# Attention outputs packed before the division, with their sums, and divided once per half of the heads

**Profiler page.** The page is one execution under the profiler, slowest core; times in us unless marked ns, Lnnn a source line. Parts: engine busy times, 40 slices in busy tenths (PEclk is TensorE's granted clock), DMA queues, the critical chain, the costliest instruction groups (busy, mean ns, idle before and its releaser), DMA issues. The chain is left out here.

```text
span 1858.4 us, 25370 instructions
## 1 busy us (share of the span) xinstructions
PE 1341.5 (72%) x9073; PEld 699.1 (38%) x9073; DVE 1253.6 (67%) x3124; ACT 679.0 (37%) x820; POOL 526.3 (28%) x388
## 2 busy tenths in 40 slices
PE   2676867777677786778876664545447998999996
PEld 2432611112311113325554443323324556655565
DVE  8567388884788856675537466996997875434443
ACT  0243125666156673244423241331332211334431
POOL 6344025001030003332306452763762700000000
PEclk9765769999789997658996766556557999799998
DMA  5422601000500003311043613003003200000000
GB/s 174 117 59 53 138 10 55 7 7 9 114 4 7 7 7 84 83 34 31 1 91 80 137 31 74 1 9 71 1 10 111 80 1 12 1 1 12 12 13 12
DMA packets 57854, 81.71 MB, mean 44 GB/s; under 512 B 18557, under 2 KB 29058, under 8 KB 57474
## 3 DMA queue, kind: packets, MB, share of 16 engines
q1 hardware_dynamic: 43906, 55.09, 11.6%
q10 hardware_dynamic: 10272, 13.47, 4.1%
q0 software_dynamic: 3552, 11.54, 2.1%
HBM read 52.05 MB, written 17.25 MB: 37 GB/s over the span
## 5 line engine op out<-in xcount | busy, mean ns | idle before, releaser
L1041 ACT ACTIVATE area<-psum 128x1024 f32<-128x1024 f32 (+1 forms) x352 | 346.0, 1028 | 371.8 <-PE psum L707 312.9
L1324 DVE TENSOR_REDUCE mhalves<-psum 128x2 f16<-128x1024 f32 x256 | 307.0, 1224 | 37.9 <-PE psum L653 32.2
L734 PE MATMUL psum<-area,vs 128*32 128x512 f32 (+1 forms) x1408 | 232.2, 740 | 9.9 <-ACT area L1041 5.3
L707 PE MATMUL psum<-qs,ks 49*128 49x512 f16 (+1 forms) x640 | 139.4, 447 | 67.2 <-DVE mhalves L1324 25.5
L1660 POOL TENSOR_SCALAR vare<-mv 128x8 f32<-128x8 f32 x16 | 4.0, 248 | 588.5 <-DVE mv L1277 524.9
L653 PE MATMUL psum<-ks,qs 49*128 49x512 f16 x512 | 108.4, 423 | 74.1 <-ACT area L1041 49.6
L518 PE MATMUL psum<-ht,wm 128*128 128x512 f16 x576 | 133.4, 394 | 14.3 <-ACT area L1065 8.4
L695 PE MATMUL psum<-identf,vs 128*77 128x128 f32 x256 | 63.7, 428 | 99.1 <-POOL vs L1724 99.1
L707 PEld LDWEIGHTS psum<-qs,ks 49*128 49x128 f16 (+1 forms) x640 | 32.0, 104 | 260.6 <-issue 117.2
L1696 POOL MEMSET qs<- 1x4096 uint32 x10 | 35.0, 3504 | 329.0 <-PE psum L707 312.2
L1326 DVE TENSOR_REDUCE m<-psum 128x8 f16<-128x616 f32 (+1 forms) x96 | 88.2, 934 | 47.7 <-PE psum L661 46.9
(11 more groups left out here) (207 smaller groups left out, 2428.9 us busy)
## 6 DMA issues: line engine op xcount, KB each, us to landing
scratch<-area SPq DMA_DIRECT2D x28, 512.0 KB, 5.3
ht<-onorm SPq DMA_DIRECT2D x288, 32.0 KB, 2.0
qs<-scratch SPq DMA_DIRECT2D x60, 128.0 KB, 4.1
qs<-scratch ACTq DMA_DIRECT2D x60, 128.0 KB, 4.4
ks<-scratch SPq DMA_DIRECT2D x24, 128.0 KB, 4.0
ks<-scratch ACTq DMA_DIRECT2D x24, 128.0 KB, 6.7
stage<-in_L_xcond_w_m_dram POOLq DMA_DIRECT2D x12, 256.0 KB, 3.4
stage<-in_L_xcond_e_w_dram POOLq DMA_DIRECT2D x12, 256.0 KB, 3.1
```

The costliest lines, as they stand in the source:

```text
L707: mm = pe.matmul(sl[k][0:nk, j * 512:(j + 1) * 512], ks[lo:lo + HALF, 2 * p + j, at_:at_ + nk], qs[lo:lo + HALF, p, qh * 512:(qh + 1) * 51 ...
L734: mm = pe.matmul(o[32 * c:32 * c + 32, :], vs[0:nk, vt, 2 * p + j, :], e[qh][0:nk, j, :], start=(kt == 0), stop=(kind != "self" or kt == T ...
L1041: act.activation(pr[0:nk, n % RP, :], src[0:nk, :], ACT.Exp, scale=SCALE).then_inc(free(("s", a, b, i)), 1)
L1324: dve.tensor_reduce(mhalves[:, p % 2, n, :, t:t + 1], src, AX.X, ALU.max, negate=True).then_inc(free(("p1", a, b, p, u)), 1)
```

**Old kernel.**

| what | value |
|---|---|
| time, median of 3 runs (lowest to highest) | 1864.25 us (1861.56 to 1865.25) |
| the profiled execution, its time and its span | 1860.17 us, 1858.4 us |
| TensorE matmul busy | 1341.5 us (72%) |
| VectorE busy | 1253.6 us (67%) |
| ScalarE busy | 679.0 us (37%) |
| GpSimd busy | 526.3 us (28%) |
| granted TensorE clock, mean | 0.802 |

**Task.**

```python
def _self_attn(h, w_qkv, b_qkv, w_so, b_so):          # layer 2; layers 0 and 1 have cross and full self-attention
    qkv = jnp.roll(h @ w_qkv + b_qkv, -SHIFT, axis=1)  # windows of 128 of the 1024 rows
    ...
    scores = jnp.einsum('bnqhd,bnkhd->bnhqk', q, k) / jnp.sqrt(jnp.float32(D)).astype(h.dtype)
    attn = jax.nn.softmax(scores, axis=-1)
    o = jnp.einsum('bnhqk,bnkhd->bnqhd', attn, v).reshape(B, L, C)
    o = jnp.roll(o, SHIFT, axis=1)
    return o @ w_so + b_so
...
x = _L0_xcond_ref(...)   # cross-attention to 77 context rows:                        x0
x = _L1_xcond_ref(...)   # self-attention, cross-attention, MLP with gelu:            s1, x1, m1
x = _L2_xcond_ref(...)   # window attention, top-16 cross-attention, SwiGLU MLP:      w2, t2, m2
x = _L3_xcond_ref(...)   # three experts with a router and a gate:                    moe
```

**Modification.** VectorE no longer normalizes pair by pair. ScalarE copies the 128 x 512 output block from PSUM to `onorm` as it is. SyncE's queue packs the 16 output rows of each head to `ht` as before, and ScalarE's queue sends 16 rows from partition 32c + 16 on, the sums, to the same rows of a second array: for the first half of the heads the other batch's part of `ht`, for the second half the 1,024 columns of `area` that held the transposed block. Those are four transfers per pair, six in the window attention. When a half of the heads (four pairs) has landed, VectorE takes the reciprocal of the 128 x 1024 sums in place and multiplies `ht` by it: the first half inside the call (at the ninth step of the fifth pair in self-attention, behind all maxima in the others), the second at the head of `post`. The output product waits for that second division; the layer norm of the next batch waits for the first one, since it overwrites the array that held the sums.

```diff
@@ -264,7 +264,7 @@
         hid32 = onorm[:].rearrange("p (r n) -> p r n", r=2)
         st = area[:, 0:2048].bitcast(F16).rearrange("p (r s n) -> p r s n", r=2, s=2)
         pr = area[:, 0:RP * L].rearrange("p (r n) -> p r n", r=RP)
-        turned = area[:, 7168:8192]
+        sums = area[:, 7168:8192]
         hid = area[:, :].bitcast(F16).rearrange("p (r s k n) -> p r s k n", r=2, s=2, k=8)
         cx = area[0:S, 4096:4608].rearrange("p (b c) -> p b c", b=B)
         cxn = area[0:S, 4608:5632].rearrange("p (v b c) -> p v b c", v=2, b=B)
@@ -389,6 +389,19 @@
                     else:
                         dst = ks[:].rearrange("p (a two) n -> p a two n", two=2)[lo:lo + D, 4 * m:4 * m + 4, par, 0:n]
                     eng.dma_start(dst, src).then_inc(sem(name), mark(name, a, b, by=16))
+
+        def sums_of(b, c):
+
+            return ht[:, 1 - b, 0, :] if c == 0 else sums
+
+        def update_left(a, b):
+
+            if b:
+                return (a, b - 1, 1)
+            i = calls.index((a, b))
+            if not i:
+                return None
+            return ("m1", B - 1, 1) if a == "w2" else (*calls[i - 1], 1)
 
         def call_before(a, b):
             i = calls.index((a, b))
@@ -749,8 +762,7 @@
 
                 wo = att_views(a)[2]
                 pe.wait_ge(sem("ld_" + a), at("ld_" + a, "all"))
-                for g in range(2):
-                    pe.wait_ge(sem(f"pack{g}"), at(f"pack{g}", a, b, HP - 2 + g))
+                pe.wait_ge(sem("scaled"), at("scaled", a, b, 1))
                 for g in range(2):
                     k = open_slot(pe, ("post", a, b, g))
                     for t in range(4):
@@ -976,6 +988,9 @@
                     src = filled(act, ("ln", i, b, c))
                     n = ln_calls.index(("ln", i, b))
                     tmp = tmp32_of(i, b, c)
+                    attn_before = [s[1:] for s in sched[:sched.index(("turn", i, b))] if s[0] == "attn"]
+                    if attn_before and c == 0:
+                        act.wait_ge(sem("scaled"), at("scaled", *attn_before[-1], 0))
                     if n:
                         emptied(act, (*ln_calls[n - 1], c))
                     body_before = sched[sched.index(("turn", i, b)) - 1]
@@ -1021,6 +1036,36 @@
                     act.wait_ge(sem("topd"), at("topd", a, b, n // 2, n % 2))
                     act.activation(top_p[n % 4], top_p[n % 4], ACT.Exp, scale=SCALE).then_inc(sem("tope"), mark("tope", a, b, n // 2, n % 2))
 
+                def out_copy(p):
+
+                    act.wait_ge(sem("pv"), at("pv", a, b, (p + 1) * per - 1))
+                    gn = group_no[(a, b, p)]
+                    if p == 0 and update_left(a, b):
+                        act.wait_ge(sem("xu"), at("xu", *update_left(a, b)))
+                    if gn > 1:
+                        before = next(k for k, v in group_no.items() if v == gn - 2)
+                        act.wait_ge(sem(f"pack{p % 2}"), at(f"pack{p % 2}", *before))
+                        act.wait_ge(sem(f"sums{p % 2}"), at(f"sums{p % 2}", *before))
+                    act.activation(onorm[:, (p % 2) * 512:(p % 2) * 512 + 512], sl[2 + 2 * (p % 2)][:, 0:512], ACT.Identity
+                                   ).then_inc(free(("o", a, b, p)), 1)
+
+                def sums_out(p):
+
+                    emptied(act, ("o", a, b, p))
+                    if p == 0 and update_left(a, b):
+                        filled(act, ("post", *update_left(a, b)))
+                    total = sums_of(b, p // 4)
+                    for c in range(4):
+                        qh, j = divmod(c, 2)
+                        row, lo, to = D * ((2 * p + j) % 8), (p % 2) * 512, qh * 512
+                        cuts = ((to, 0, 512),)
+                        if kind == "win":
+                            cuts = ((to + SHIFT, 0, 512),) if qh == 0 else ((to + SHIFT, 0, 512 - SHIFT), (0, 512 - SHIFT, SHIFT))
+                        for dst, src, n in cuts:
+                            act.dma_start(total[row:row + D, dst:dst + n], onorm[32 * c + D:32 * c + 2 * D, lo + src:lo + src + n]
+                                          ).then_inc(sem(f"sums{p % 2}"), mark(f"sums{p % 2}", a, b, p, by=16))
+
+                per = len(steps_of(kind)) // HP
                 if kind == "top":
                     top_side(start)
                 for i in range(len(steps_of(kind))):
@@ -1039,6 +1084,20 @@
                             top_exp(2 * HP - 1)
                     else:
                         act.activation(pr[0:nk, n % RP, :], src[0:nk, :], ACT.Exp, scale=SCALE).then_inc(free(("s", a, b, i)), 1)
+                    if per == 2 and i >= 4 and i % 2:
+                        out_copy(i // 2 - 2)
+                    elif per == 2 and i >= 6:
+                        sums_out(i // 2 - 3)
+                    elif per > 2 and i >= per and i % per == 3:
+                        out_copy(i // per - 1)
+                    elif per > 2 and i >= per and i % per == 4:
+                        sums_out(i // per - 1)
+                if per == 2:
+                    out_copy(HP - 2)
+                    sums_out(HP - 3)
+                out_copy(HP - 1)
+                for p in (HP - 2, HP - 1) if per == 2 else (HP - 1,):
+                    sums_out(p)
 
             def mlp(m, b, lowering):
                 if lowering:
@@ -1049,7 +1108,7 @@
                         filled(act, ("post", m, b - 1, r))
                     elif r == 0 and calls_before_mlp(m):
                         dve_done = calls_before_mlp(m)
-                        act.wait_ge(sem("on"), at("on", *dve_done, HP - 1))
+                        act.wait_ge(sem("scaled"), at("scaled", *dve_done, 1))
                     for j in range(4 if m == "m1" else 8):
                         src = filled(act, ("up", m, b, r, j))
                         for n in range(2 if m == "m1" else 1):
@@ -1374,26 +1433,6 @@
                         else:
                             maxima(t[1], t[2]) if t[0] == "p1" else turned_out(t[1])
 
-                def normalize(p, part):
-
-
-                    gn = group_no[(a, b, p)]
-                    tv = turned[:, (p % 2) * 512:(p % 2) * 512 + 512]
-                    if part:
-                        if gn > 1:
-                            pb = group_key(gn - 2)
-                            dve.wait_ge(sem(f"pack{p % 2}"), at(f"pack{p % 2}", *pb))
-                        dve.transpose(onorm[:, (p % 2) * 512:(p % 2) * 512 + 512], tv).then_inc(sem("on"), mark("on", a, b, p))
-                        return
-                    dve.wait_ge(sem("pv"), at("pv", a, b, (p + 1) * per - 1))
-                    if gn > 1:
-                        dve.wait_ge(sem("on"), gn - 1)
-                    dve.transpose(tv, sl[2 + 2 * (p % 2)][:, 0:512]).then_inc(free(("o", a, b, p)), 1)
-                    emptied(dve, ("o", a, b, p))
-                    tq = tv.rearrange("p (q d) -> p q d", d=32)
-                    linked(dve.reciprocal(rec[:, 0:16], tq[:, :, D]))
-                    linked(dve.tensor_tensor(tq[:, :, 0:D], tq[:, :, 0:D], rec[:, 0:16].unsqueeze(2).to_broadcast([P, 16, D]), ALU.mult))
-
                 side(start)
                 if norms_ahead:
                     ln(*norms_ahead.pop())
@@ -1401,16 +1440,18 @@
                 per = len(steps) // HP
                 for i, (p, qh, kt) in enumerate(steps):
                     side(ahead[i])
-                    if per == 2 and i >= 4:
-                        normalize(p - 2, i % 2)
-                    elif per > 2 and p and i % per in (2, 3):
-                        normalize(p - 1, i % per - 2)
-                for q in (HP - 2, HP - 1) if per == 2 else (HP - 1,):
-                    for part in range(2):
-                        normalize(q, part)
-
-            def group_key(n):
-                return next(k for k, v in group_no.items() if v == n)
+                    if per > 2 and p == HP // 2 and i % per == 8:
+                        divide(a, b, 0)
+                if per == 2:
+                    divide(a, b, 0)
+
+            def divide(a, b, c):
+
+                for g in range(2):
+                    dve.wait_ge(sem(f"pack{g}"), at(f"pack{g}", a, b, HP // 2 * (c + 1) - 2 + g))
+                    dve.wait_ge(sem(f"sums{g}"), at(f"sums{g}", a, b, HP // 2 * (c + 1) - 2 + g))
+                linked(dve.reciprocal(sums_of(b, c), sums_of(b, c)))
+                dve.tensor_tensor(ht[:, b, c, :], ht[:, b, c, :], sums_of(b, c), ALU.mult).then_inc(sem("scaled"), mark("scaled", a, b, c))
 
             added = []
             norms_ahead = []
@@ -1435,6 +1476,7 @@
                     dve.tensor_tensor(xs, tmp, xs, ALU.add).then_inc(sem("xu"), mark("xu", s, b, r))
 
             def post(a, b):
+                divide(a, b, 1)
                 for g in range(2):
                     update(a, b, g, ATT[a]["gate"])
 
@@ -1820,7 +1862,9 @@
 
                 def pack(p):
 
```

(4 more changed lines are left out.)

**Predicted.** No single engine fills the span: VectorE, ScalarE and TensorE hand three PSUM slots round, working in series between calls. 78 + 12 + 30 - 28 = 92 us slower, said as 80 for hiding behind transfers: 1945 us, range 1880 to 2005.

**Effect.** Slower: a run takes 10.6% more time than it did.

The changed kernel took 2061.73 us (median of 4 runs, 2051.07 to 2065.91) against 1863.13 us for the kernel before beside it: ratio 1.1056, 95% interval 1.101 to 1.1103. It is 199 us slower; the profiled execution's span grew from 1858.4 to 2062.8 us. VectorE's busy time fell only from 1253.6 to 1233.1 us, ScalarE's rose from 679.0 to 717.1 us (without the issues), the mean granted TensorE clock went from 0.802 to 0.773.

What follows compares the result with a forecast made beforehand.

Steps and rivals of the forecast that it cites:

- the seams: Between calls, the second division stands between the next projection's splits and the output product: 6 to 11 us at ten places, 78 us.
- The price of the wide reciprocal: On VectorE, 6.25 ns an element drawn on to 1,024 columns: about 6.5 us, so 7.7 us a division with the multiply.
- The rival: On VectorE, the wide reciprocal costs no more than 1.2 us: 137 us relieved, about 1835 us; chance of faster 0.15.
- ScalarE's tail: From a call's last exponential to the next layer norm: no term; copy and issues were priced only per pair, 5.1 us.
- The cross and window passes: In six cross and window calls, ScalarE's copy and four issues per pair, partly hidden by maxima: 5 us each, 30 us.
- The self calls: First division stops the maxima inside two calls: 6 us each, 12 us; 2.32 us VectorE against 3.1 us ScalarE about even.
- The top-16 calls: Two calls bound by VectorE lose six normalizations of 2.32 us each: 28 us back.

**Why the prediction had the direction right and the size wrong.**

Two steps of the sum failed: the seams between calls were put at 78 us and cost 124, and the time ScalarE takes at the end of a call was put at nothing and cost 51. The main cause of the 199 us is the place of the second division: it stands in VectorE's program between the splits of the next projection and the update, and the output product waits for it. That stage, the seam, grew from 20.1 to 144.1 us in ten calls. Leaving those divisions out alone brought the time from 2061.7 to 1983.5 us; moving them ahead of the splits, with the same work, brought it to 1992.4 us. The other 46 us at the seams I put down to the output product, which used to run under the splits; no run brought these back alone. The second cause is what ScalarE has to issue: without the transfers of the sums the kernel took 1975.1 us, and the seams stayed as they were.

- **The price of the wide reciprocal: right.** The prediction drew the step of 6.25 ns an element between 8 and 16 elements on to 1,024 and got 6.5 us; it took 6.55 us. The rival, that it would cost the 1.2 us of other operations of that width, fell with this row. VectorE saved 20.5 us of busy time where 31 were reckoned: the 186 us of the normalization were added up row by row, but instructions that follow each other overlap, and with all of it and the divisions left out busy time fell by 173.4 us. The Trainium skill ("VectorE: DVE Perf Modes", First, the fixed hardware budget) says that the reciprocal is an iterative divide with a repeat count of 8. It gives no time there; in this trace the reciprocal took 6.55 us where a multiply of the same size took 1.22 us.
- **The seams: the mis-sized term.** "6 to 11 us at each of ten seams, 78 us" was 12.4 us each, 124 us. The division was counted, the output product behind it too low: before, it ran under the splits at no cost, and now its first half, about 5.5 us, lies bare between the division and the update. Moving the sum from 92 to 80 us, for what should hide behind transfers, was sound: the starts of the calls gave 14 us back, since the next queries had landed by then (in the second cross call TensorE waited 3.27 us for them before, and not at all in the changed kernel).
- **ScalarE's tail: left out of the sum.** After the last exponential of a call the copies and the issues of the last pairs stand ahead of the next layer norm on the same engine. That cost 51 us in ten calls, the largest error of all (the seams were 46 us off); without the transfers 34 us of it vanished. The prediction priced the issues as a slower pace inside the calls and did not ask what follows them in ScalarE's program.
- **The cross and window passes: right in size.** 30 us were said, for the copy and the issues of each pair; the six passes, each from a call's first to its last exponential, grew by 31.8 us, and without the transfers of the sums they were shorter than before.
- **The self calls: too low.** The first division was to cost 6 us in each and the rest to come out even; the passes grew by 13.8 and 15.9 us. The division stalls TensorE for 7.3 us in each, and without the transfers of the sums the two passes were 8.7 us shorter together, so the trade of VectorE's normalization for ScalarE's issues was a loss. About 6 us of the growth are not assigned, no more than such a pass differs between two runs: the first took 200.7 us, and 206.0 us with the second division left out, which stands behind it.
- **The top-16 calls: half.** 28 us back were said, six normalizations in each call; their passes shrank by 14.4 us. Only some four of the eight normalizations stood ahead of the last selection in VectorE's program, the others fell where it had finished.
- **What the relief was worth.** Taking the normalization off VectorE with nothing but the copy put in its place gained 20 us, 1841.5 against 1861.9 us, of 173 us of busy time. Most of VectorE's work there had hidden behind other waits. With ScalarE's copy in its place, no placement of the divisions can then be expected to win more than about 1%; that follows from this run and was not built.

The terms as measured, 124 (seams) + 51 (ScalarE's tail) + 30 (self calls) + 32 (cross and window calls) - 14 (top-16 calls) - 14 (starts of the calls) - 3 (layer norm to splits), make 206 us; the prediction had 92 and said 80.

**What to carry to other kernels.**

Before work is gathered into fewer, larger operations, ask where the large one will stand in its engine's program: interleaved with waits, the eight small normalizations of each call together cost this kernel 20 us more than a plain copy, while one 7.8 us division on the seam of each call cost 78 us in ten calls, and the 46 us more at the seams are put down to TensorE's work that had run for free. A signal that was given by a transfer and is now given by an engine arrives only when that engine's program gets there. Issuing transfers is work of the issuing engine, which the busy share does not show: read what stands behind the issues in the same program.

**What the runs showed of the hardware.**

A reciprocal took 203 ns on 8 elements of a partition, 253 ns on 16 and 6,551 ns on 1,024: 6.25 ns for each further element, by the first two as by the last two. Dividing 128 x 1,024 by sums that are spread over all rows took as long as more than three normalizations of a pair, 7.8 against 2.32 us each, though it needs no transposes.

A transfer of 16 rows of 2 KB takes its issuing engine 0.6 us (2.44 to 2.73 us for four), on ScalarE as on SyncE; 352 of them on ScalarE cost 87 us. The Trainium skill ("Perfetto Trace Analysis", DMA Optimizations) says that balancing transfers over the engines that can issue them may help where generating descriptors is the limit. No run here put the sums on SyncE's queue to compare; what the runs show is the price on ScalarE, whose exponentials and layer norms stand behind the issues.

TensorE's f32 products at the seam also became longer, and the idle time before them goes with it. At the eight seams with a projection the 32 matmuls of an output product took 7.1 to 7.4 us in the kernel before, at a granted clock of 1.00, and 8.7 to 10.2 us in the changed kernel, at 0.70 to 0.82. Between the two self calls of the changed kernel the granted clock was 1.00 during the 48 matmuls of the projection and 0.50, the lower of its two levels (1.2 against 2.4 GHz), from 537.0 to 544.8 us, while TensorE stood idle; it was 0.59 in the first 4.2 us of the output product and 1.00 behind them. With the second division left out, but its signal still behind the splits, these products had 0.75 to 0.83; with the division moved ahead of the splits, where the product follows the projection, seven of the eight had 1.00 again, though the mean clock of the span was the same 0.778 in both. The lower clock is thus a part of what the seams cost, contained in the stages above. (The 346 and 391 ns of the group in the pages mix these products with f16 products of the projections, about 272.5 ns in either kernel.)
